# A transformer kernel on one core: PSUM banks in one pool, the maxima's split on GpSimd

## The edit

Before, the banks have fixed roles: 0 to 2 for a ring of scores, turned maxima and outputs, 3 and 4 for transposed scores, 5 for the weighed values, 6 and 7 in turn for every other tile. After, all but bank 5 form one pool; each tile takes the bank that the planner's simulation has free first, and at most four score tiles and three transposed ones are open at a time. The negation disappears: the constant rows of the stacked keys are -1. VectorE keeps one small operation per unit of the second half of the queries (the greater of two partial maxima), GpSimd does the split in four operations, and the addition of the rotary embedding moves from VectorE to GpSimd. The maxima have two buffers. The planner waits 2 us more (`MARGIN`) ahead of the turning of the maxima and holds the next stack's load back until a unit's scores are out. Its order is computed anew with these. The narrow tiles of transposed scores are packed (`PACK_T`): where 128 queries are left, the products of four heads go into one bank, where 256 are left those of two, and one exponential and one masking take them together. The untransposed score tiles stay one head to a bank, masked by VectorE (`PACK_S` is off).

```diff
-S_BANKS = (0, 1, 2)
-ST_BANKS = (3, 4)
 O_BANK = 5
-X_BANKS = (6, 7)
+PACK_S, PACK_T = False, True
+BANKS = (0, 1, 2, 3, 4, 6, 7)
+S_MOST, ST_MOST = 4, 3
+MARGIN = 2.0
+HOLD = 0
...
+    "most": (0.0, ("DVE", 0.19)), "mx": (0.0, ("POOL", 1.15)),
...
-    "rot": (0.0, ("DVE", 1.5), ("POOL", 1.0)), "add": (0.0, ("DVE", 0.68)), "p0": (0.0, ("ACT", 0.63)),
+    "rot": (0.0, ("DVE", 1.5), ("POOL", 1.0)), "add": (0.0, ("POOL", 1.2)), "p0": (0.0, ("ACT", 0.63)),
...
+def packed_t(j, c):
+    a, z = query_range(j, c)
+    return {P: 4, 2 * P: 2}.get(z - a, 1) if PACK_T else 1
...
+    def take(self, key):
+        b = self.free.index(min(self.free))
+        self.place[key] = (b, self.used[b])
+        self.used[b] += 1
+        self.free[b] = NEVER
+        return b
...
+    def st_time(self):
+        return max(self.bank_time(), self.st[-ST_MOST] if len(self.st) >= ST_MOST else 0.0)
...
     def ring_time(self):
-        return self.ring[-len(S_BANKS)] if len(self.ring) >= len(S_BANKS) else 0.0
+        return max(self.bank_time(), self.ring[-S_MOST] if len(self.ring) >= S_MOST else 0.0)
...
             def scores_t(u, j, h):
...
-                pe.matmul(st_bank[n % len(ST_BANKS)][:, cols], stk_k[0:ROWS, slot, h, P * j:P * (j + 1)],
-                          stk_q[0:ROWS, slot, h, cols], start=True, stop=True).then_inc(st_full, 1)
+                cols, width = slice(a - BANK * c, z - BANK * c), z - a
+                for k in range(packed_t(j, c)):
+                    ins = pe.matmul(out[:, width * k:width * (k + 1)], stk_k[0:ROWS, slot, h + k, P * j:P * (j + 1)],
+                                    stk_q[0:ROWS, slot, h + k, cols], start=True, stop=True)
+                ins.then_inc(done, 1)
...
             def exponentials(u, j, h):
...
-                act.activation(probs[:, step % PBUF, h, cols], st_bank[n % len(ST_BANKS)][:, cols], ACT.Exp, scale=SCALE)\
-                    .then_inc(exp_done, 1)
+                k = packed_t(j, c)
+                src = arrived(act, ("st", u, j, h))[:, 0:k * (z - a)].rearrange("q (k w) -> q k w", k=k)
+                act.activation(probs[:, step % PBUF, h:h + k, cols], src, ACT.Exp, scale=SCALE)\
+                    .then_inc(read_out(("st", u, j, h)), 1)
...
+            def rotate(*key):
+                o, r, w = PROJ["qk", *key], ROPE["rot", *key], key[4]
+                pool.wait_ge(cos_ready, r + 1)
+                pool.wait_ge(sin_ready, r + 1)
+                pool.tensor_tensor(qf[o % QRING], qs[w], qc[w], ALU.add).then_inc(rope_ready, 1)
...
+            def split_max(u):
...
+                done(pool.tensor_copy(mparts[:, :, 0], value))
+                done(pool.tensor_tensor(low[:], value, mparts[:, :, 0], ALU.subtract))
+                done(pool.tensor_copy(mparts[:, :, 1], low[:]))
+                pool.tensor_tensor(mparts[:, :, 2], low[:], mparts[:, :, 1], ALU.subtract).then_inc(mx_ready, 1)
...
-            def split_max(u):
-                c = UNITS[u][3]
-                dve.wait_ge(s_drained, RING[score_items(u)[-1]] + 1)
-                link(dve.tensor_reduce(negm[:].rearrange("q i h -> q h i"), mx[:, :, :, 0:c + 1], AX.X, ALU.max, negate=True))
-                link(dve.tensor_copy(mparts[:, :, 0], negm[:]))
-                link(dve.tensor_tensor(negr[:], negm[:], mparts[:, :, 0], ALU.subtract))
-                link(dve.tensor_copy(mparts[:, :, 1], negr[:]))
-                dve.tensor_tensor(mparts[:, :, 2], negr[:], mparts[:, :, 1], ALU.subtract).then_inc(mx_ready, 1)
+            def greater(u):
+                in_sbuf(dve, score_items(u)[-1])
+                dve.tensor_tensor(mx[:, u % 2, :, :, 1], mx[:, u % 2, :, :, 0], mx[:, u % 2, :, :, 1], ALU.max).then_inc(most_ready, 1)
...
-                dve.memset(stk_k[ROWS_A:P, i, :, :], 1.0)
+                dve.memset(stk_k[ROWS_A:P, i, :, :], -1.0)
```

More of the change, by code:

```diff
@@ L179, with packed @@
 NEVER = 1e9
-TILES = ("xt", "yt", "qk_", "v_", "ao_", "logit_", "at", "g", "h1_", "hid", "fo", "route_", "up_", "down")
+TILES = ("xt", "yt", "qk_", "v_", "ao_", "logit_", "at", "g", "h1_", "fo", "route_", "up_", "down")
 def score_items(u):
     b, l, g, c = UNITS[u]
-    return [("s", u, i, h, p) for i in reversed(range(TPC * c, TPC * (c + 1))) for h in range(HG) for p, _ in score_parts(i)]
+    return [("s", u, i, h, p) for i in reversed(range(TPC * c, TPC * (c + 1)))
+            for p, width in score_parts(i) for h in range(0, HG, packed(width))]
+def packed(width):
+    return {P: 4, 2 * P: 2}.get(width, 1) if PACK_S else 1
+def packed_t(j, c):
+    a, z = query_range(j, c)
+    return {P: 4, 2 * P: 2}.get(z - a, 1) if PACK_T else 1
 def needed(u):
@@ L218, in __init__ @@
         self.pe, self.busy = 0.0, {"ACT": 0.0, "DVE": 0.0, "POOL": 0.0, "SP": 0.0}
-        self.chains, self.ready, self.locks = [[], [], [], []], [0.0] * 4, {}
-        self.free, self.turn, self.ring, self.st, self.steps, self.pvs, self.held = [0.0, 0.0], 0, [], [], {}, [], []
+        self.chains, self.ready, self.locks = [[] for _ in range(5)], [0.0] * 5, {}
+        self.free, self.used, self.place = [0.0 if b >= SETUP_BANKS else NEVER for b in BANKS], [0] * len(BANKS), {}
+        self.ring, self.st, self.stepped, self.steps, self.pvs, self.held = [], [], 0, {}, [], []
         self.parts, self.rows, self.out, self.moving = {}, {}, {}, 0.0
@@ L255, in chain_time, with bank_time @@
         time = self.ready[n]
[L256 to L261, removed]
-        return time
+        for item in step[0]:
+            if item[0] == "hid":
+                time = max(time, self.st_time())
+            elif item[0] in TILES or item[0] == "z" and item[3] == 0:
+                time = max(time, self.bank_time())
+        return time
+    def bank_time(self):
+        return min(self.free)
+    def take(self, key):
[6 more added lines that the diff above has]
+        return max(self.bank_time(), self.st[-ST_MOST] if len(self.st) >= ST_MOST else 0.0)
     def give(self, n):
@@ L275, in give @@
                 time = max(self.ready[n], start)
[L276 to L280, removed]
+            if item[0] in TILES or item[0] == "hid" or item[0] == "z" and item[3] == 0:
+                b = self.take(item[:3] if item[0] == "z" else (item[0].rstrip("_"), *item[1:]))
+                if item[0] == "z":
+                    self.sums = b
+                elif item[0] != "hid":
+                    self.open[n] = b
             for engine, length in rest:
@@ L284, in give @@
                 if item[3] == OC - 1:
-                    time = self.free[1 - self.turn % 2] = self.on("DVE", time, 0.8)
+                    time = self.free[self.sums] = self.on("DVE", time, 0.8)
+            elif item[0] == "hid":
+                self.st.append(time)
+                self.free[b] = time
             elif pe and item[0][-1] != "_":
                 self.free[self.open[n]] = time
+            if item[0] == "mx":
+                self.waiting.append((item[1], time + MARGIN))
             if item[0] == "p2":
@@ L304, in ring_time, with may_load @@
     def ring_time(self):
-        return self.ring[-len(S_BANKS)] if len(self.ring) >= len(S_BANKS) else 0.0
+        return max(self.bank_time(), self.ring[-S_MOST] if len(self.ring) >= S_MOST else 0.0)
     def score_time(self):
         u = self.s_unit
-        if u == len(UNITS):
+        if u == len(UNITS) or u > 1 and ("mx", u - 2) not in self.at:
             return None
         return max(self.loads[u], self.ring_time()) if u in self.loads else None
+    def may_load(self, u):
+        if u == len(UNITS) or not needed(u) <= set(self.parts) or u >= NBUF and u - NBUF not in self.done:
+            return False
+        return u <= self.s_unit or not (self.waiting or self.chains[4] or len(self.s_items) <= HOLD)
     def load_stack(self):
         u = self.next_load
-        if u == len(UNITS) or not needed(u) <= set(self.parts) or u >= NBUF and u - NBUF not in self.done:
+        if not self.may_load(u):
             return
@@ L327, in score @@
         width = dict(score_parts(i))[p]
-        self.pe = max(self.pe, self.score_time()) + width / 2400 + 0.003
-        diagonal = BANK * p + width == P * (i + 1)
-        end = self.on("DVE", self.pe + HOP, (0.2 if diagonal else 0.15) + width / 960)
+        n, diagonal = packed(width), BANK * p + width == P * (i + 1)
+        start = max(self.pe, self.score_time())
+        b = self.take(item)
+        self.pe = start + n * (width / 2400 + 0.003) + (n * P / 2400 if n > 1 else 0.0)
+        end = self.on("DVE", self.pe + HOP, (0.2 if diagonal and n == 1 else 0.15) + n * width / 960)
         self.ring.append(end)
+        self.free[b] = end
         self.put(item, end)
         if not self.s_items:
-            end = self.on("DVE", 0.0, 1.1)
-            self.put(("mx", u), end)
-            self.waiting.append((u, end))
+            self.chains[4] += [("after", item)] + ([("after", ("mt", u - 1))] if u else []) + [([("most", u)], "")] * UNITS[u][3] + [([("mx", u)], "")]
```

(85 more changed lines are left out.)

136 lines of the change are left out of this document (66 added, 70 removed).

## The program it belongs to

```python
x = x + _L0_attn_ref(_layernorm(x), w_qkv, w_out)            # causal softmax attention, 16 heads of 16
x = x + _L0_ffn_ref(_layernorm(x), proj, C1, Win1, Wout1, C2, Win2, Wout2)   # entmax gates, gelu
x = x + _L1_attn_ref(_layernorm(x), Wq_down, ..., Wc)        # causal attention with rotary halves
x = x + _L1_ffn_ref(_layernorm(x), Ws1, Ws2, W1, W2, Wr)     # squared relu, shared and routed experts
...
att = jnp.einsum('bhqd,bhkd->bhqk', q, k) * scale
att = jnp.where(causal, att, -jnp.inf)
att = jax.nn.softmax(att, axis=-1)
y = jnp.einsum('bhqk,bhkd->bhqd', att, v)
```

## The kernel as it stood

| what | before |
| --- | --- |
| median of 3 runs | 3288.05 us (3277.61 to 3293.05) |
| the profiled execution | 3268.96 us, its span 3267.1 us |
| TensorE (PE) busy | 2958.2 us, 91% |
| VectorE (DVE) busy | 2447.2 us, 75% |
| ScalarE (ACT) busy | 2018.0 us, 62% |
| GpSimd (POOL) busy | 1082.0 us, 33% |
| mean granted TensorE clock | 0.981 |

### Profiler output for the unedited kernel

One profiled execution on the slowest core, in us unless ns is written; L12 is line 12 of the kernel. 1 busy time (PEld: TensorE's weight loads), 2 busy tenths in 40 slices (PEclk: granted clock), 3 DMA queues, 4 the chain that ended last, 5 costly groups with the idle time before them and its releaser, 6 DMA issues.

```text
span 3267.1 us, 57797 instructions
## 1 busy us (share of the span) xinstructions
PE 2958.2 (91%) x17271; PEld 1344.2 (41%) x17271; DVE 2447.2 (75%) x8243; ACT 2018.0 (62%) x4348; POOL 1082.0 (33%) x2540
## 2 busy tenths in 40 slices
PE   5788989999899989999899998999889999899896
PEld 3333443444344433434334443443444444343433
DVE  4576788859878588885878768886787848877682
ACT  3456555766567655766557665676656766566654
POOL 2314331425223351334313253232521435222411
PEclk9899999999999999999999999999999999999998
DMA  5513342335224342333514244142532434222420
GB/s 158 141 21 89 74 95 47 104 82 119 54 53 118 78 115 52 83 83 78 120 35 104 62 107 91 42 97 67 131 79 43 112 81 113 52 60 67 102 60 14
DMA packets 241216, 268.41 MB, mean 82 GB/s; under 512 B 19568, under 2 KB 208912, under 8 KB 240912
## 3 DMA queue, kind: packets, MB, share of 16 engines
q1 hardware_dynamic: 240912, 264.66, 34.0%
HBM read 162.35 MB, written 100.66 MB: 81 GB/s over the span
## 4 chain that ended last, share of the span: by engine, by line
PE 57%; DVE 22%; ACT 10%; issue 4%; DMA 3%; POOL 2%; SPq 2%; ACTq 0%; DVEq 0%; POOLq 0%
PE ps L1083 11%; PE ps L1066 11%; PE ps L1049 10%; PE ps L1024 6%; DVE ps L1599 6%; ACT probs L1369 5%; DVE mx L1602 4%; PE ps L1016 4%; PE ps L1155 3%; PE ps L1150 3%; ACT xn L1318 2%; PE ps L1004 2%; DMA stk_k<-k 1%; PE ps L1142 1%; PE ps L1091 1%
## 5 line engine op out<-in xcount | busy, mean ns | idle before, releaser
L1369 ACT ACTIVATE probs<-ps 128x512 f32<-128x512 f32 (+3 forms) x3072 | 1374.7, 491 | 740.6 <-PE ps L1066 718.8
L1599 DVE CUSTOM_DVE_ANT_0 ps<-ps,mask_b 128x512 f32<-128x512 f32 (+3 forms) x2048 | 978.0, 503 | 278.6 <-PE ps L1049 271.7
L1527 POOL TENSOR_SCALAR_AFFINE_SELECT probs<-probs 128x128 f32<-128x128 f32 x2048 | 599.6, 302 | 1772.4 <-ACT probs L1369 1744.3
L1066 PE MATMUL ps<-stk_q,stk_k 115*128 115x512 bf16 (+3 forms) x3072 | 876.8, 331 | 82.5 <-ACT probs L1369 52.4
L1049 PE MATMUL ps<-stk_k,stk_q 112*128 112x512 bf16 (+3 forms) x3072 | 845.0, 330 | 80.3 <-DVE mx L1599 41.0
L1602 DVE TENSOR_REDUCE mx<-ps 128x1 f32<-128x512 f32 x1024 | 702.0, 686 | 112.9 <-PE ps L1049 109.0
L1083 PE MATMUL ps<-probs,vaug 128*17 128x512 f32 (+3 forms) x6144 | 615.8, 493 | 19.4 <-POOL probs L1527 10.3
L1066 PEld LDWEIGHTS ps<-stk_q,stk_k 115*128 115x128 bf16 x3072 | 277.8, 98 | 645.3 <-ACT probs L1369 474.6
L1049 PEld LDWEIGHTS ps<-stk_k,stk_q 112*128 112x128 bf16 x3072 | 287.0, 98 | 567.9 <-issue 452.2
L1599 DVE DVE_READ_ACCUMULATOR2_ANT mx<- 128x1 f32 x2048 | 286.4, 140 | 0.0
L1016 PE MATMUL ps<-turned,wqkv 128*128 128x512 f32 x512 | 269.2, 613 | 3.1 <-ACT turned L1305 2.3
(11 more groups left out here) (147 smaller groups left out, 2816.3 us busy)
## 6 DMA issues: line engine op xcount, KB each, us to landing
k<-parts SPq DMA_DIRECT2D x128, 384.0 KB, 3.6
stk_q<-q SPq DMA_DIRECT2D x256, 192.0 KB, 4.2
stk_k<-k SPq DMA_DIRECT2D x128, 384.0 KB, 6.2
q<-parts SPq DMA_DIRECT2D x64, 384.0 KB, 3.0
stk_k<-k SPq DMA_DIRECT2D x128, 192.0 KB, 4.4
x<-in_L_attn_x SPq DMA_DIRECT2D x16, 512.0 KB, 4.8
k<-parts SPq DMA_DIRECT2D x64, 128.0 KB, 3.8
stk_q<-q SPq DMA_DIRECT2D x128, 64.0 KB, 6.6
```

Source lines behind the costliest of these rows:

```text
L1066: pe.matmul(st_bank[n % len(ST_BANKS)][:, cols], stk_k[0:ROWS, slot, h, P * j:P * (j + 1)], stk_q[0:ROWS, slot, h, cols], start=True, stop ...
L1369: act.activation(probs[:, step % PBUF, h, cols], st_bank[n % len(ST_BANKS)][:, cols], ACT.Exp, scale=SCALE)\
L1527: pool.affine_select(out=diag, in_=diag, compare_op=ALU.is_ge, fill=0.0, base=0, pattern=[[1, P]], channel_multiplier=-1).then_inc(p_ready, 1)
L1599: dve.tensor_tensor_reduce(tile, tile, mask_b[:, BANK - width:BANK], 1.0, LOWEST, ALU.add, ALU.max, top)\
```

## Measured

The kernel now needs 2.3% less time.

The changed kernel takes 3209.16 us (3205.91 to 3215.03), beside 3285.57 us of the kernel before (3277.61 to 3293.05): 76.4 us less, a ratio of 0.977 with a 95% interval of 0.9741 to 0.9798. The range given (3085 to 3285) holds it; the gain is 71% of the 108 us that the sum had.

What follows compares the result with a forecast made beforehand. Nothing was held to bound the kernel alone; TensorE leads, briefly held up by engines emptying its banks. Savings of 55 + 10 + 35 + 8 = 108 us gave 3180 us, range 3085 to 3285 us.

Steps and rivals of the forecast that it cites:

- the sum: Whole kernel: 55 + 10 + 35 + 8 = 108 us less.
- the first term: TensorE's bank waits: the pool removes about half of 111 us shown, 55 us, and some hidden ones, 10 us.
- A fifth of what VectorE loses: VectorE loses near 178 us of work; a fifth counts on the path, 35 us.
- Fewer exponentials: ScalarE: 512 exponentials become 128, 142 us becoming 77 us, of which 8 us counts.
- The strongest way to the other side: Maxima come later through margin and GpSimd's queue, waits open in 64 of 128 units: 148 us more, 3436 us.

Runs made afterwards that it cites:

- the three parts: Bank pool, split and rotary addition on GpSimd, and packing; all undone against the changed kernel, order computed anew: 3339.9 us, ratio 1.0171.

## Looking back

### Why the prediction was right, and where it was off

The direction was right, the range held, and the first term, fewer waits for banks, names the right mechanism; the sum was not right. The main cause of the gain is the pool of banks with the order that the planner makes for it: with the seven banks in fixed roles again, all other parts of the change kept and the order computed anew, the kernel took 3286.5 us beside 3286.1 us before the change and 3209.2 us after it. TensorE's waits for a bank that an exponential or a maximum must free were 111.3 us before, 46.0 us after, and 143.9 us with the roles put back. That these waits go with the pool, whatever the order, is seen over all kernels: 41.6 to 64.5 us in the seven that have the pool, 111.3 to 164.9 us in the four with fixed roles. That the time goes with it too is likely, since all seven (3208.6 to 3279.8 us) are quicker than all four (3285.6 to 3355.2 us), but some by little. Point by point:

- **The pool takes away half of the waits for banks, 55 us, and some hidden ones, 10 us.** These waits fell by 65.3 us in the trace, by 52.0 us if every bank that a score tile may wait for is counted, and putting the roles back cost 77.3 us. A little undersized in sum, and split the wrong way: with the roles back TensorE's idle time rose by 21.7 us and its busy time by 51.8 us, so that most of the loss did not show as a wait.
- **A fifth of what VectorE loses reaches the end, 35 us.** With the split of the maxima and the rotary addition on VectorE again it took 34.5 us more. The size is right, but that is partly luck: two orders of identical instructions lay 63.3 us apart, and this kernel had a new order too, so what is the engine's time and what the order's can't be told. It also hangs on the pool: with fixed roles, the relief of VectorE together with packing only made up for the 54 us that the rest of the change costs.
- **Fewer exponentials are worth 8 us.** The term counted the 512 exponentials of 128 columns only, 65 us of ScalarE's time, and left out the 512 of 256 columns (386 ns each before) that are packed too; ScalarE's busy time fell by 112.7 us in all. With order and banks kept, taking them per head again cost 4.5 us, within the scatter. But with packing switched off and the order computed anew the kernel took 70.6 us more, and with per-head exponentials in packed banks and a new order 67.8 us more. Identical instructions in two orders lie 63.3 us apart. So the fewer and shorter exponentials are not what packing gave. Whether it is the order found with it or the fewer hand-overs of a bank from TensorE to ScalarE is open: the banks were never unpacked with the order kept.
- **The terms simply add up to 108 us: this is the step that failed.** The measured 76.4 us are 32 us less. Undoing the three parts one by one costs 182.4 us, undoing all at once 130.7 us and not 76.4 us, because the kernel then stands 54 us above the one before. So the three parts were undersized, 108 us for 130.7, and the sum had no term for what the rest of the change costs, 54 us: its new order, the maxima in two buffers and the planner's new rules. The two errors partly cancel, and it is luck that 3209.2 us came within 30 us of the 3180 predicted. In the trace of the changed kernel two waits of TensorE have grown; that they are the 54 us is not shown: for the moved rows of the maxima, 13.1 us before and 38.3 us after, and for normalised tokens, 18.1 and 35.7 us, 42.8 us more together. The second has the moved rotary addition in its chain: at 287 us of the span GpSimd spends 1.27 us on it with a norm's root still to come, and TensorE stands for 7.94 us.
- **The strongest way to the other side, that maxima come later, with up to 148 us more.** It was of the right kind, since the wait for their rows is the largest that TensorE has after the change. Its size was far too large, and the reason given, GpSimd's queue and the planner's 2 us of margin, is not borne out. It counted 2 us of waiting in each of 64 units; TensorE waited for GpSimd's split 2.6 us in all, where it had waited 11.8 us for VectorE's. With the split back on VectorE the wait for the moved rows was 45.4 us; with the margin and the rule for loads gone (and the three parts undone) the kernel was 15 us slower, not faster.
- **Nothing was said of the clock.** The mean granted clock fell from 0.981 to 0.959 in the profiled executions, which is at most 70 us if TensorE always sets the pace, and some 50 us by the other executions (0.976 to 0.961). In the 7.94 us wait it fell from 1.00 to 0.50, the lower of its two levels, and was back at 1.00 only some 25 us after TensorE had gone on; in that stretch a full-width score product took 510 ns in the mean where it takes 380 ns elsewhere in the same execution. The page "TensorE: Matmul & The Clock Gate" of the Trainium skill, in Part 1 on the clock gate, says that the default state is throttled and activity releases it; the trace agrees, with the fall from 1.00 to 0.50 in that wait.

What stays open: the pool was only ever tried with an order of its own, as a bank is part of the order. The 77.3 us are therefore the pool with what the planner makes of it. The 98 us that the waits for banks rose with the roles put back say that the banks are in it; how much the order adds is not known. The planner's own simulation, with its table of durations, is no safe guide to it: from the changed kernel to the one with fixed roles its end moves by 78.0 us (77.3 measured), from the changed kernel to the one with per-head exponentials and a new order by 12.6 us (67.8 measured). Nor is it known which feature of the order is worth 63 us, nor what the 54 us consist of.

### What to carry to other kernels

Where a program computes the instruction order from a table of durations, an experiment that undoes one part changes two things. Run it once with the order kept, above all when its effect is many times the work it moves: here 4.5 and 67.8 us for the same edit to the instructions. A pool that all tiles share was worth more here than relief of an engine that empties it (77 and 35 us, each with an order of its own, where the order alone can be worth 63 us). Take the waits for a buffer from TensorE's rows first, and add to the sum a term for the wait that will come next, here for the maxima and the norms.

### What the runs showed of the hardware

TensorE executed the same 17271 products in every kernel, and yet the mean granted clock of the profiled executions was 0.981 in the kernel before (0.976 in the median of its others), 0.969 with fixed roles put back, 0.959 in the changed kernel, and 0.951 with per-head exponentials in a new order. With these instructions and the order kept it was 0.963. All kernels with the pool lie at 0.963 or below, all with fixed roles at 0.969 or above. The changed kernel has a lower clock than the slowest (0.959 for 3209.2 us, 0.970 for 3355.2 us), so the clock alone ranks nothing.

Exponentials of 128x512 took 599 ns in the mean before and 610 ns after, nearly the same in the pooled kernel without packing (609 ns), and 598 ns where only the fixed roles were put back. The counts of columns and partitions are the same. Why the instruction takes 2% longer with the pool was not tried.
